# Store slots in a buffer of their own, and the next image's first halo rows issued before the last four stores

## The chip, the cores and the metric

One core of a Trainium2 chip runs the whole program. The metric is the device time of one execution in microseconds (us). The core has a matmul engine (TensorE, in the profile PE; its weight loads are PEld), a vector engine (VectorE, DVE), a scalar engine (ScalarE, ACT), a general one (GpSimd, POOL) and SyncE (SP), which here issues every DMA. Each runs its own instruction list in order, and they meet only at semaphores.

## The reference

`x` is 16 images of 16 channels of 512 x 512 float32. Two residual layers follow each other:

```
# layer 0: group norm, then a 3x3 convolution whose kernel is a routed mix of three experts
x = x + conv3x3_reflect(gn(x), sum_n softmax(mean(gn(x)) @ fc_w.T + fc_b)[n] * w_experts[n]) + bias
# layer 1: group norm, then a complex 3x3 convolution in the frequency domain
x = x + irfftn(complex_conv3x3(rfftn(gn(x)), w_real, w_imag) + b)
```

A 3x3 convolution needs, beside a strip of rows, the row above it and the row below it.

## The kernel before, in words

An image is cut into 64 strips of 8 rows (D = 8, NS = 64); a strip lies in SBUF as 128 partitions (16 channels x 8 rows) by 512 columns. The images are worked on one after the other, and of each image the first layer is done whole before the second. A loop over the first 15 images, in which the next image exists, is followed by a copy of its body for the last one. In an image there are four phases:

* **Route.** VectorE has collected the statistics of the image's 64 strips. It and TensorE turn them into the group norm and the routing (`route`), and VectorE mixes the three experts into the convolution weights `wc` (main taps) and `wh` (taps that reach into halo rows). TensorE fills its waits with matmuls whose result nobody reads (`keep_warm`, L396). For images after the first, `route` also holds the `unfold` of the last two strips of the image before (VectorE forms the output rows and writes them to the store slot `yt`, L808 to L813).
* **Conv.** 16 turns (IT) of four strips (UN). SP loads strips into `xs` (four slots), and, for each pair of strips, the rows above and below into `halo` (two slots, v = 0 and 1; six DMAs of 64 KB a pair, L283). GpSimd copies the reflected columns at the edges (`edges`, L355 to L361) once `x_loaded` and `halo_loaded` say that a pair has landed, and then raises `edges_ready`; TensorE waits for that at the head of a pair and starts with L440. ScalarE and VectorE fold the result into `x1` (SBUF holds the whole image).
* **A middle part**, in which the second layer's norm and its row terms are formed.
* **Mixing.** 16 turns of four strips. TensorE, VectorE and ScalarE form the second layer's output. SP here issues for each strip: the strip's mixing weights (L303), the store of the strip four back (L292, `store`), and the load of a strip of the *next* image (L310), whose statistics VectorE takes (L786). After the last turn SP has four stores left; between the second and the third it issues the next image's first four strips (`load_first`, L250), for which it waits until all statistics have been read.

The two halo slots and the two store slots share memory: `yt` is the second half of the tile `halo` (which is also lent to row terms of the middle part). So at the head of an image's conv SP waits until the last two stores have landed (`y_stored`), and only then issues the twelve DMAs that fill both halo slots. That wait and the branch for the first turn are in `conv_turn` of the SP program.

Of the kernel before, what the change touches and what calls it, by code (L numbers as in the profile page):

```python
# [29 lines left out]
P = 128  # L30
C = 16
W = 512
D = 8
NS = W // D
HW2 = W // 2
UN = 4
IT = NS // UN
# [29 lines left out]
def emit(nc, x, e_main, e_halo, bias, fcw, fcb, d_all, gf_raw, em, frow, trig, hmat, hmat16, modt, gavg, ghalo, ident, sel,  # L67
# [3 lines left out]
    with ExitStack() as ctx:  # L71
        def sb(name, shape, dt=F32):
            return ctx.enter_context(nc.sbuf_tensor(name, shape, dt))

        def sem(name):
            return ctx.enter_context(nc.semaphore(name))
# [3 lines left out]
        s = sdict  # L80
        x_loaded = [[sem(f"x_loaded{v}{w}") for w in range(2)] for v in range(2)]
        halo_loaded = [sem(f"halo_loaded{i}") for i in range(2)]
        w_loaded = [sem(f"w_loaded{i}") for i in range(UN)]
        w_stored = [sem(f"w_stored{i}") for i in range(2)]
        y_stored = [sem(f"y_stored{i}") for i in range(2)]
# [25 lines left out]
        xparts = sb("xparts", [P, 2, 3, W])  # L111
# [10 lines left out]

        halo = sb("halo", [P, 2, 2, HALO_W])
        hflat = halo[:].rearrange("k a b c -> k (a b c)")
        yt = hflat[:, 2 * W:4 * W].rearrange("k (a b) -> k a b", a=2)

        rf = hflat[0:NF, 0:3 * W].rearrange("k (t a b c) -> k t a b c", t=3, a=2, b=2)
        btf = hflat[:, 3 * W:4 * W].rearrange("k (a b c) -> k a b c", a=2, b=2)
# [1 line left out]
        xf = acc[:].rearrange("k t (a b c) -> k t a b c", a=2, b=2)  # L130
        yp = sb("yp", [P, 2, 2, 2, P])
        tmph = yp[:, :, 0]
        junk = sb("junk", [P, 2, HW2], mybir.dt.bfloat16)
        junk2 = sb("junk2", [P, 4, P], mybir.dt.bfloat16)
        bst = sb("bst", [P, NS, 6])
        ghalo_raw = bst[:].rearrange("k a b -> k (a b)")[:, 0:96]

# [5 lines left out]
        fsel = sb("fsel", [P, 2])  # L143
        bterm = sb("bterm", [P, 2, 2, P])
        ffull, flow = yp[:, 0], yp[:, 1]
        fhigh = yt[:, 0].rearrange("k (a b c) -> k a b c", a=2, b=2)
        sm = sb("sm", [P, 48])
        small = sb("small", [P, 12, NX])
        xsum = sb("xsum", [P, NS])
# [55 lines left out]
        def turns(eng, body, peel_first=False, peel_last=False):  # L205

            lo, hi = int(peel_first), IT - int(peel_last)
            if peel_first:
                body(0)
            with eng.Fori(lo, hi) as it:  # L210
                body(it)
            if peel_last:
                body(IT - 1)

        def settle(eng):

            eng.sem_inc(s["waits_passed"], 1)
# [3 lines left out]
        @block.sync  # L221
        def _(sp):
            sp.dma_start(biast[:], bias.rearrange("(c d) x -> d c x", d=D), allow_slow_non_contiguous=True).then_inc(
                s["consts_loaded"], 16)
            for dst, src in const_dmas:
                sp.dma_start(dst, src).then_inc(s["consts_loaded"], 16)

            for u in range(UN):
                sp.dma_start(xs[:, u // 2, u % 2, 1:1 + W], x5[0, u]).then_inc(x_loaded[u // 2][u % 2], 16)

            def weights_turn(it):
                for u in range(UN):
                    sp.wait_ge(s["wj_built"], it * UN + u + 3)
                    sp.dma_start(scratch[it * UN + u], wring[:, u % 2]).then_inc(
                        w_stored[u % 2], 16)
                    if not isinstance(it, int):

                        sp.wait_ge(s["stats_read"], it * UN + u + 1 + UN)
                        sp.dma_start(xs[:, u // 2, u % 2, 1:1 + W], x5[0, it * UN + u + UN]).then_inc(
                            x_loaded[u // 2][u % 2], 16)  # L240
            turns(sp, weights_turn, peel_last=True)
            for u in range(2):
                sp.wait_ge(w_stored[u], 16 * (NS // 2) + 16)

            def load_first(b):

                sp.wait_ge(s["stats_read"], b * NS + NS + 4)
                settle(sp)
                for u in range(UN):
                    sp.dma_start(xs[:, u // 2, u % 2, 1:1 + W], x5[b, u]).then_inc(x_loaded[u // 2][u % 2], 16)  # L250

            def image(b, more):
                def conv_turn(it):
                    first, last = isinstance(it, int) and it == 0, isinstance(it, int) and it == IT - 1
                    def load_x(u):

                        sp.wait_ge(s["conv_done"], b * NS + it * UN + u + 1)
                        settle(sp)
                        sp.dma_start(xs[:, u // 2, u % 2, 1:1 + W], x5[b, it * UN + u]).then_inc(
                            x_loaded[u // 2][u % 2], 16)  # L260

                    if first:

                        sp.wait_ge(s["y_done"], b * NS + 4)
                        for q in range(2):
                            sp.wait_ge(y_stored[q], b * (16 * NS // 2) + 16)
                        settle(sp)
                    for u in range(UN):
                        i = it * UN + u
                        if u % 2 == 0:  # L270
                            if not first:
                                sp.wait_ge(s["halo_done"], b * (NS // 2) + it * 2 + u // 2 - 1)
                                settle(sp)
                            inner = x[b, :, D * i + D - 1:D * i + D + 1] if isinstance(i, int) else x[b, :, bass.ds(D * i + D - 1, 2)]
                            if first and u == 0:
                                outer = x[b, :, 1:2 * D + 1:2 * D - 1]
                            elif last and u == UN - 2:
                                outer = x[b, :, W - 2 * D - 1:W - 1:2 * D - 1]
                            else:
                                outer = x[b, :, bass.ds(D * i - 1, 2, 2 * D + 1)]  # L280
                            for half, rows in ((0, outer), (64, inner)):
                                for t in range(3):
                                    sp.dma_start(halo[half + C * t:half + C * (t + 1), u // 2, :, 3 - t:3 - t + W],  # L283
                                                 rows).then_inc(halo_loaded[u // 2], 16)
                        if not first:
                            load_x(u)
                turns(sp, conv_turn, peel_first=True, peel_last=True)

                def store(b, i, slot):
                    sp.wait_ge(s["y_out_ready"], b * NS + i + 1 + 2)  # L290
                    settle(sp)
                    sp.dma_start(o5[b, i], yt[:, slot]).then_inc(y_stored[slot], 16)  # L292


                sp.wait_ge(s["conv_done"], b * NS + NS + 4)
                settle(sp)

                def mix_turn(it):
                    for u in range(UN):
                        i = it * UN + u  # L300

                        sp.wait_ge(s["y_done"], b * NS + i + 1)
                        sp.dma_start(wring[:, u], scratch[i]).then_inc(w_loaded[u], 16)  # L303

                        if not (isinstance(it, int) and it == 0):
                            store(b, i - 4, u % 2)
                        if more:

                            sp.wait_ge(s["stats_read"], b * NS + NS + i + 1)
                            sp.dma_start(xs[:, u // 2, u % 2, 1:1 + W], x5[b + 1, i]).then_inc(  # L310
                                x_loaded[u // 2][u % 2], 16)
                turns(sp, mix_turn, peel_first=True)
                store(b, NS - 4, 0)
                store(b, NS - 3, 1)
                if more:
                    load_first(b + 1)
                store(b, NS - 2, 0)
                store(b, NS - 1, 1)

            load_first(0)  # L320
            with sp.Fori(0, B - 1) as b:
                image(b, True)
            image(B - 1, False)
            for q in range(2):
                sp.wait_ge(y_stored[q], B * (16 * NS // 2) + 16)
# [837 lines left out]
```

## Time and profile before

| what | value |
|---|---|
| median of 3 runs (lowest, highest) | 9285.0 us (9277.84, 9285.94) |
| the profiled execution: its time, its span | 9292.59 us, 9290.8 us |
| PE, PEld, DVE busy | 86%, 53%, 88% of the span |
| ACT, POOL busy | 60%, 6% |
| mean granted TensorE clock | 0.969 of full speed |
| DMA | 1160.66 MB, mean 125 GB/s |
| the chain that ended last | PE 42%, DVE 37%, issue 12%, DMA 3%, DVE queue 2%, SP queue 2% |

Busy shares are means over phases of different nature. "Issue" is time in which an engine waited for nothing that the profile shows.

### The profile page before, as it was taken

What the parts mean: (1) busy time and instruction counts of PE and PEld (TensorE: products, weight loads), DVE (VectorE), ACT (ScalarE), POOL (GpSimd) and SP (SyncE); (2) the same over time, 40 slices, a digit from 0 to 9 for tenths busy, and PEclk for the clock granted to TensorE, in tenths of its full rate; (3) what the DMA queues carried; (4) which work ended last, traced back from release to release, by engine and by line L of the source; (5) the groups of instructions that cost most, each with busy time, mean ns of one, the idle gap of its engine ahead of it and who ended that gap; (6) DMA issues with size and microseconds to landing.
All of it is one profiled execution on the core that took longest, in us unless ns stands there. A gap on an engine that the chain in (4) does not pass through costs nothing.

```text
span 9290.8 us, 433191 instructions
## 1 busy us (share of the span) xinstructions
PE 8014.3 (86%) x159170; PEld 4956.6 (53%) x159170; DVE 8163.3 (88%) x25345; ACT 5550.4 (60%) x13698; POOL 572.0 (6%) x2725
## 2 busy tenths in 40 slices
PE   1989889898898988989889798897989889898898
PEld 0374554736547365473645637456374564736547
DVE  6898988989889898898988989888898888988889
ACT  1484664846648475583755737557484664846648
POOL 2100001010000100001000010000100001010000
PEclk9999999999999999999999999999999999999999
DMA  5454444544445444454444544445454454544533
GB/s 152 114 137 129 117 132 112 141 128 117 132 112 143 126 117 130 111 141 126 119 130 112 140 122 124 131 115 135 116 134 129 115 134 111 142 127 115 135 101 94
DMA packets 743466, 1160.66 MB, mean 125 GB/s; under 512 B 108632, under 2 KB 250856, under 8 KB 742968
## 3 DMA queue, kind: packets, MB, share of 16 engines
q1 hardware_dynamic: 743096, 1155.29, 47.3%
q8 instruction: 286, 4.69, 0.2%
q14 instruction: 84, 0.69, 0.0%
HBM read 878.03 MB, written 276.82 MB: 124 GB/s over the span
## 4 chain that ended last, share of the span: by engine, by line
PE 42%; DVE 37%; issue 12%; DMA 3%; DVEq 2%; SPq 2%; ACT 1%; POOL 1%; ACTq 0%; POOLq 0%
PE tps L448 10%; PE tps L440 9%; PE tps L452 8%; DVE xparts L996 7%; DVE yp L808 6%; PE tps L445 5%; DVE xparts L998 5%; DVE acc L986 4%; DVE acc L991 3%; DVE acc L990 3%; PE pj L429 3%; DVE bst L786 2%; DVE acc L985 2%; DVE halo L813 1%; PE tps L529 1%
## 5 line engine op out<-in xcount | busy, mean ns | idle before, releaser
L529 PE MATMUL tps<-wring,xparts 32*128 32x64 f32 x32768 | 1901.6, 295 | 838.2 <-DVE xparts L998 835.6
L529 PEld LDWEIGHTS tps<-wring,xparts 32*128 32x128 f32 x32768 | 1539.4, 188 | 1231.6 <-DVE xparts L998 895.8
L613 ACT ACTIVATE yp<-tps 128x256 f32<-128x256 f32 x1024 | 649.1, 634 | 1850.9 <-PE tps L452 1745.3
L536 PE MATMUL tps<-wring,xparts 32*128 32x64 f16 x98304 | 1694.0, 190 | 34.2 <-issue 33.7
L536 PEld LDWEIGHTS tps<-wring,xparts 32*128 32x128 f16 x98304 | 1647.9, 104 | 38.2 <-issue 38.0
L448 PE MATMUL tps<-xs,wc 128*128 128x512 f32 x2048 | 1125.1, 631 | 0.0
L684 ACT ACTIVATE tcols<-tps 128x1024 f32<-128x1024 f32 x1024 | 1033.8, 1010 | 97.0 <-PE tps L536 94.6
L642 ACT ACTIVATE xparts<-acc 128x512 f16<-128x512 f32 x1024 | 645.5, 630 | 717.8 <-DVE acc L986 717.8
L452 PE MATMUL tps<-xs,wc 128*128 128x512 f32 x2048 | 1044.6, 591 | 0.0
L440 PE MATMUL tps<-xs,wc 128*128 128x512 f32 x2048 | 984.0, 603 | 67.4 <-POOL halo L361 67.0
L900 DVE SCALAR_TENSOR_TENSOR junk<-x,tr 128x128 bf16<-128x128 f32 x4096 | 945.2, 286 | 0.0
L890 DVE SCALAR_TENSOR_TENSOR acc<-x,mod,acc 128x512 f32<-128x512 f32 x1024 | 769.8, 752 | 136.4
L884 DVE SCALAR_TENSOR_TENSOR x<-tps,sm,yp 128x256 f32 x1024 | 493.3, 482 | 429.2 <-ACT yp L613 303.8
L602 ACT ACTIVATE junk<-x,sm 128x256 bf16 x1024 | 491.4, 480 | 486.5 <-DVE x L886 486.5
L893 DVE SCALAR_TENSOR_TENSOR acc<-x,mod,acc 128x512 f32<-128x512 f32 x1024 | 763.7, 746 | 0.0
L448 PEld LDWEIGHTS tps<-xs,wc 128*128 128x128 f32 x2048 | 327.3, 188 | 762.9 <-issue 762.9
L808 DVE TENSOR_TENSOR yp<-yp,x 128x512 f32<-128x512 f32 x1024 | 700.4, 684 | 22.1 <-ACT yp L673 21.7
L996 DVE TENSOR_TENSOR xparts<-acc,xparts 128x512 f16<-128x512 f32 x1024 | 700.9, 684 | 2.5 <-ACT xparts L642 2.5
L786 DVE BATCH_NORM_STATS2 bst<-xs 128x512 f32 (+1 forms) x1024 | 702.8, 686 | 0.2 <-DMA xs<-in_x 0.2
L998 DVE TENSOR_TENSOR xparts<-acc,xparts 128x512 f16<-128x512 f32 x1024 | 700.6, 684 | 0.0
L440 PEld LDWEIGHTS tps<-xs,wc 128*128 128x128 f32 x2048 | 375.9, 190 | 591.0 <-issue 513.3
L452 PEld LDWEIGHTS tps<-xs,wc 128*128 128x128 f32 x2048 | 386.5, 189 | 492.5 <-issue 492.5
(209 smaller groups left out, 13882.9 us busy)
## 6 DMA issues: line engine op xcount, KB each, us to landing
xs<-in_x SPq DMA_DIRECT2D x2048, 256.0 KB, 4.2
out<-halo SPq DMA_DIRECT2D x1024, 256.0 KB
halo<-in_x SPq DMA_DIRECT2D x3072, 64.0 KB, 2.2
wring<-wj_scratch SPq DMA_DIRECT2D x1024, 128.0 KB, 4.1
wj_scratch<-wring SPq DMA_DIRECT2D x64, 128.0 KB, 2.4
x<-in_d_all SPq DMA_DIRECT2D x1, 1152.0 KB
x<-in_e_main SPq DMA_DIRECT2D x1, 576.0 KB
x<-in_e_halo SPq DMA_DIRECT2D x12, 24.0 KB
```

Of the source, the lines that this page charges most:

```text
L440: nc.tensor.matmul(cps[u], wc[:, 0], xs[:, u // 2, u % 2, 0:W], start=True, stop=False)
L448: one = nc.tensor.matmul(cps[w], wc[:, 1], xs[:, w // 2, w % 2, 1:1 + W], start=False, stop=False)
L452: nc.tensor.matmul(cps[w], wc[:, 2], xs[:, w // 2, w % 2, 2:2 + W], start=False, stop=True).then_inc(s["conv_done"], 1)
L529: nc.tensor.matmul(tps[:, o:o + 4 * C], xn[rows, v, sg, p], wplain[rows, u], start=True, stop=False)
L536: last = nc.tensor.matmul(tps[:, o:o + 4 * C], x16[rows, v, 1 + t, hs, sg, p], wmix[rows, u, t, hmv], start=False, stop=(t, n) == (1, 2))
L684: nc.scalar.activation(tcols[:, v].rearrange("k m (q n) -> k q m n", q=4), tps[:].rearrange("k (q m n) -> k q m n", q=4, n=2 * C)[:, :, 0: ...
L786: nc.vector.bn_stats(bst[:, i], xs[:, v, w, 1:1 + W]).then_inc(s["stats_read"], 1)
L808: tt(yp[:, v], yp[:, v], x1[:, i], ALU.add).then_inc(s["yr_ready"], 1)
L890: stt(acc[:, 1], xf, mod[:, 0, bass.ds(i, 1)], acc[:, 1], ALU.mult, ALU.add).then_inc(s["accc_done"], 1)
L900: last = stt(junk2[:, 2 * t + p], x1[:, i, 1, p], 1.0, tr[:, t, p], ALU.mult, ALU.mult, accum_out=sjt[:, 2 * t + p, u:u + 1])
L996: tt(x16[:, v, 1, 1], xf[:, 1], x16[:, v, 1, 0], ALU.subtract)
L998: tt(x16[:, v, 2, 1], xf[:, 2], x16[:, v, 2, 0], ALU.subtract).then_inc(s["x_ready"], 1)
```

## The change

The store slots `yt` become a tile of their own, and the memory for it comes from two scratch outputs that nobody reads (`junk`, `junk2`), which now lie in a part of `xparts` that the conv leaves unused. `fhigh` keeps its place in `halo`. Since halo slots are then free from the end of an image's conv on, save for the middle part, the six DMAs of a pair become a function `load_halos`. The twelve DMAs for the next image's first four strips are issued right after the last turn of the mixing, ahead of the last four stores; for the first image after `load_first(0)`. The waits for `y_done` and `y_stored` at the head of the conv fall away, and with them SP's first conv turn: turn 1 is written out, turns 2 to 14 are the loop, turn 15 is written out.

```diff
-        yt = hflat[:, 2 * W:4 * W].rearrange("k (a b) -> k a b", a=2)
+        yt = sb("yt", [P, 2, W])
...
-        junk = sb("junk", [P, 2, HW2], mybir.dt.bfloat16)
-        junk2 = sb("junk2", [P, 4, P], mybir.dt.bfloat16)
+        junk = xparts[:, 0, 0, 0:HW2].bitcast(mybir.dt.bfloat16).rearrange("k (a b) -> k a b", a=2)
+        junk2 = xparts[:, 0, 0, HW2:W].bitcast(mybir.dt.bfloat16).rearrange("k (a b) -> k a b", a=4)
...
-        fhigh = yt[:, 0].rearrange("k (a b c) -> k a b c", a=2, b=2)
+        fhigh = hflat[:, 2 * W:3 * W].rearrange("k (a b c) -> k a b c", a=2, b=2)
...
+            def load_halos(b, i, u, first, last):
+
+                inner = x[b, :, D * i + D - 1:D * i + D + 1] if isinstance(i, int) else x[b, :, bass.ds(D * i + D - 1, 2)]
+                if first:
+                    outer = x[b, :, 1:2 * D + 1:2 * D - 1]
+                elif last:
+                    outer = x[b, :, W - 2 * D - 1:W - 1:2 * D - 1]
+                else:
+                    outer = x[b, :, bass.ds(D * i - 1, 2, 2 * D + 1)]
+                for half, rows in ((0, outer), (64, inner)):
+                    for t in range(3):
+                        sp.dma_start(halo[half + C * t:half + C * (t + 1), u // 2, :, 3 - t:3 - t + W],
+                                     rows).then_inc(halo_loaded[u // 2], 16)
...
-                    if first:
-
-                        sp.wait_ge(s["y_done"], b * NS + 4)
-                        for q in range(2):
-                            sp.wait_ge(y_stored[q], b * (16 * NS // 2) + 16)
-                        settle(sp)
                     for u in range(UN):
                         i = it * UN + u
                         if u % 2 == 0:
-                            if not first:
-                                sp.wait_ge(s["halo_done"], b * (NS // 2) + it * 2 + u // 2 - 1)
-                                settle(sp)
...
-                        if not first:
-                            load_x(u)
-                turns(sp, conv_turn, peel_first=True, peel_last=True)
+                            sp.wait_ge(s["halo_done"], b * (NS // 2) + it * 2 + u // 2 - 1)
+                            settle(sp)
+                            load_halos(b, i, u, False, last and u == UN - 2)
+                        load_x(u)
+                for it in range(1, 2):
+                    conv_turn(it)
+                with sp.Fori(2, IT - 1) as it:
+                    conv_turn(it)
+                conv_turn(IT - 1)
...
                 turns(sp, mix_turn, peel_first=True)
+                if more:
+                    for u in (0, 2):
+                        load_halos(b + 1, u, u, u == 0, False)
                 store(b, NS - 4, 0)
                 store(b, NS - 3, 1)
...
             load_first(0)
+            for u in (0, 2):
+                load_halos(0, u, u, u == 0, False)
```

SP is the only engine whose order changes. Its rows before, from the last DMA of the mixing loop to the end of an image that has a next one (`ISA` is an address or register step, `[waits ...]` names the semaphores):

```order
L310 DMA xs<-in_x 128x1x512
L210 REGISTER_ALU
L210 COMPARE_AND_BRANCH
L292 DMA out<-halo 8x16x512 [waits y_out_ready] x2
L247 ISA
L250 DMA xs<-in_x 128x1x512 [waits stats_read]
L250 DMA xs<-in_x 128x1x512 x3
L292 DMA out<-halo 8x16x512 [waits y_out_ready] x2
L321 REGISTER_ALU
L321 COMPARE_AND_BRANCH
```

The same place in the changed program (its lines are five or more further down: L256 is the halo load, L264 `load_first`):

```order
L210 COMPARE_AND_BRANCH
L256 ISA
L256 DMA halo<-in_x 16x2x512 x3
L256 ISA
L256 DMA halo<-in_x 16x2x512 x3
L256 ISA
L256 DMA halo<-in_x 16x2x512 x3
L256 ISA
L256 DMA halo<-in_x 16x2x512 x3
L292 DMA out<-yt 8x16x512 [waits y_out_ready] x2
L264 DMA xs<-in_x 128x1x512 [waits stats_read]
L264 DMA xs<-in_x 128x1x512 x3
```

Twelve halo DMAs, which wait for nothing, now stand in SP's queue between the last strip load of the mixing and the four last stores.

The second place is the head of the loop over images, that is the start of an image's conv on SP, before:

```order
L321 UNCONDITIONAL_BRANCH
L321 ISA
L266 ISA [waits y_done]
L283 ISA [waits y_stored0,y_stored1]
L283 DMA halo<-in_x 16x2x512 x3
L283 ISA
L283 DMA halo<-in_x 16x2x512 x3
L283 ISA
L283 DMA halo<-in_x 16x2x512 x3
L283 ISA
L283 DMA halo<-in_x 16x2x512 x3
```

and in the changed program:

```order
L256 DMA halo<-in_x 16x2x512 x12
L326 UNCONDITIONAL_BRANCH
L326 ISA
L256 ISA [waits halo_done]
L256 DMA halo<-in_x 16x2x512 x3
L256 ISA
```

The waits for `y_done` and `y_stored` and the twelve DMAs behind them are gone from the loop; the first thing that SP waits for in an image is `halo_done`, TensorE's release of a halo slot. The twelve for the first image stand once ahead of the loop.

## Rows read from the trace of the kernel before

**Rows 1.** The page: the span.

```profile
span 9290.8 us, 433191 instructions
```

**Rows 2.** Waits: engine line (who waits) <- who ended it: us total, times, longest.

```profile
POOL xs L355 <- DMA halo<-in_x: 291.2, 31, 19.1
...
PE tps L440 <- POOL halo L361: 67.0, 42, 2.3
...
PE pstat L402 <- issue: 35.1, 15, 4.0
```

**Rows 3.** Chain of waits from the first image to the second: start us, us, what.

```profile
765.09 4.61 DMA out<-halo
...
772.28 2.31 DMA halo<-in_x
```

**Rows 4.** Timeline of PE there: start us, us, instruction [idle before it <- releaser].

```profile
758.53 0.48 PE L402 MATMUL pstat<-sm,g1m 128*128 128x1 f32 x2 [2.17 <-issue]
...
765.70 0.58 PE L410 MATMUL pstat<-fcwt,pmb 128*128 128x3 f32 x2 [3.93 <-DVE pmb L843]
...
771.45 2.53 PE L396 MATMUL pbf<-h 128*128 128x512 f16 x11
775.98 1.98 PE L440 MATMUL tps<-xs,wc 128*128 128x512 f32 x4 [2.00 <-POOL halo L361]
...
790.91 1.98 PE L440 MATMUL tps<-xs,wc 128*128 128x512 f32 x4 [1.98 <-POOL halo L361]
```

**Rows 5.** Timeline of SP's DMA queue there.

```profile
746.58 0.58 SPq L310 DMA_DIRECT2D xs<-in_x  x1
750.02 3.86 SPq L292 DMA_DIRECT2D out<-halo  x2
754.16 3.08 SPq L250 DMA_DIRECT2D xs<-in_x  x4
...
786.68 2.77 SPq L283 DMA_DIRECT2D halo<-in_x  x6
```

**Rows 6.** Timeline of DVE there.

```profile
752.97 0.69 DVE L786 BATCH_NORM_STATS2 bst<-xs 128x6 f32<-128x512 f32 x1
753.81 1.89 DVE L820 BATCH_NORM_AGGREGATE sm<-bst 128x2 f32<-128x384 f32 x1 [0.15 <-DVE bst L786]
...
762.78 0.43 DVE L812 TENSOR_TENSOR halo<-yp 128x256 f32<-128x256 f32 x1
...
771.92 0.15 DVE L870 SCALAR_TENSOR_TENSOR sm<-pstat,biast 128x1 f32<-128x1 f32 x1
```

**Rows 7.** Timeline of PE in the first image's route.

```profile
198.60 0.59 PE L410 MATMUL pstat<-fcwt,pmb 128*128 128x3 f32 x2 [1.47 <-DVE pmb L843]
...
204.35 2.53 PE L396 MATMUL pbf<-h 128*128 128x512 f16 x11
...
206.72 1.88 PE L440 MATMUL tps<-xs,wc 128*128 128x512 f32 x4
...
221.34 1.98 PE L440 MATMUL tps<-xs,wc 128*128 128x512 f32 x4 [1.77 <-POOL halo L361]
```

**Rows 8.** Timeline of POOL in the first image's route.

```profile
201.27 0.27 POOL L355 COPY xs<-xs 128x4 f32<-128x4 f32 x1 [9.99 <-DMA halo<-in_x]
```

**Rows 9.** Timeline of PE between later images.

```profile
1342.11 3.58 PE L440 MATMUL tps<-xs,wc 128*128 128x512 f32 x4 [1.90 <-POOL halo L361]
...
3049.06 4.18 PE L396 MATMUL pbf<-h 128*128 128x512 f16 x11
...
8762.15 1.98 PE L440 MATMUL tps<-xs,wc 128*128 128x512 f32 x4 [1.65 <-POOL halo L361]
```

**Rows 10.** Busy by stretch: from:to us, PE PEld DVE ACT POOL, clock, DMA share, GB/s.

```profile
756.00:758.00 2.00, 0.35 (x3) 0.00 (x0) 0.00 (x0) 1.59 (x4) 0.95 (x1) 1.00 0.97 301
...
1342.00:1346.00 4.00, 3.89 (x8) 1.18 (x12) 0.00 (x0) 0.00 (x0) 0.84 (x5) 0.57 0.13 38
```

**Rows 11.** Line L283: duration ns min/median/max of its issues.

```profile
L283 SPq DMA_DIRECT2D halo<-in_x x3072: 312/370/1535, 195.3 to 8971.5; - x192
```

More of the change, by code:

```diff
@@ L253, in conv_turn @@
                 def conv_turn(it):
-                    first, last = isinstance(it, int) and it == 0, isinstance(it, int) and it == IT - 1
+                    last = isinstance(it, int) and it == IT - 1
                     def load_x(u):
@@ L270, in conv_turn @@
                         if u % 2 == 0:
-                            if not first:
-                                sp.wait_ge(s["halo_done"], b * (NS // 2) + it * 2 + u // 2 - 1)
-                                settle(sp)
[L274 to L284, printed above, removed]
-                        if not first:
-                            load_x(u)
-                turns(sp, conv_turn, peel_first=True, peel_last=True)
+                            sp.wait_ge(s["halo_done"], b * (NS // 2) + it * 2 + u // 2 - 1)
[7 more added lines that the diff above has]
+                conv_turn(IT - 1)
                 def store(b, i, slot):
```

## The prediction

> **What bounds the kernel now.** I read the page first: the profiled execution spans 9290.8 us [rows 1], and its own time, 9292.6, is 7.6 us above the median of the runs. Differences are taken in the trace and subtracted from the median, 9285.0. Then the list of waits, for what a halo row can hold up. GpSimd waited 31 times for halo DMAs, 291 us in all, and TensorE waited 42 times, 67.0 us in all, at the head of a pair of strips for GpSimd's edge copies [rows 2]. GpSimd's waits cost nothing in themselves; TensorE's can. To see where the 42 lie I followed TensorE's timeline at each image. Thirteen stand at the first pair of an image after the first, from 2.00 us at 775.98 [rows 4] to 1.65 at 8762.15 [rows 9], together 25.0. Most others stand one turn later, at strip 4, as the 1.98 us at 790.91 [rows 4], and a few elsewhere.
>
> The chain of waits says what is behind the first kind: the last store issued (765.09) takes 4.61 us to land, to 769.70; SP then issues halo rows, whose last for a pair lands at 772.28 + 2.31 = 774.59 [rows 3]; GpSimd copies edges; TensorE starts at 775.98 [rows 4]. Meanwhile the convolution weights and the bias term were done at 772.07 [rows 6], and TensorE had only filler matmuls to finish. The reader is to see two strands that meet at L440: route (weights, then eleven filler matmuls) and store, halo, edges. The second arrives last in 13 of 15 images.
>
> **The change, part by part.**
>
> *The halo strand leaves the place.* In the first image no store is in the way, and the trace shows what then bounds the start: the eleven fillers start at 204.35 and L440 at 206.72, 2.37 us later with no wait [rows 7]. In the second image the same distance is 775.98 - 771.45 = 4.53 [rows 4]. Difference 2.16, where the row calls 2.00 a wait; and the first group of L440 takes 1.98 after a wait [rows 4], 1.88 without [rows 7]. So each wait is worth its own length plus 0.16 plus 0.10: 25.0 + 13 x 0.26 = 28.4 us. In the two images without such a wait the fillers ran at half clock (4.18 us for eleven at 3049.06 [rows 9] against 2.53 [rows 4]) and covered the halo strand; there I count nothing.
>
> *The clock.* In five of the thirteen images the granted clock fell to the lower of its two levels (1.2 instead of 2.4 GHz) just as the conv began, right behind the wait: the third image's stretch from 1342 to 1346 has a mean of 0.57 [rows 10], and its first L440 group took 3.58 us [rows 9] against 1.98 [rows 4]. 1.6 us each is 5 x 1.6 = 8.0. In none of the three images without the wait did it fall there. With fillers running into L440 the stretch ahead is busy, so I expect these five gone; only three images speak for it, so this term may be 0.
>
> *Twelve DMAs in front of the last stores.* Six halo DMAs take 2.77 us of SP [rows 5], so 0.46 each and 5.5 for twelve. SP has issued its last strip load by 746.58 + 0.58 = 747.2; the stores that followed at 750.02 [rows 5] now start at 752.7. They carry two covers. VectorE needs the first of them landed at L812, 762.78 [rows 6]: 752.7 + 0.7 + 4.6 for landing is 758.0, 4.8 spare. `load_first`, at 754.16, moves by about the 0.7 us by which the two stores now crowd it, to end near 757.9 instead of 754.16 + 3.08 = 757.2 [rows 5]; its strips are needed at 773.8, 15 us later. With those covers this part costs 0. If halo issues were slow the cover would go, see the rivals.
>
> *The last statistics.* The last strip load (746.58) is issued ahead of the twelve, its reader runs at 752.97, and the aggregate ends at 755.70, whereas TensorE's L402 starts at 758.53 [rows 4, 6]. So 2.8 us, and what the strip has in hand, are spare. Twelve halo DMAs of 64 KB are 0.77 MB, which at 301 GB/s [rows 10] is 2.6 us even if all went first. Cost 0.
>
> *GpSimd's ten edge copies* of the first two pairs move from behind 774.59 [rows 3] to about 759 to 762, when the strips have landed, beside VectorE's route. The first image has them beside route already: they start at 201.27 [rows 8], within L410 to the second fillers, 198.60 to 204.35, which is 5.75 us [rows 7]; the second image has none there and takes 765.70 to 771.45, 5.75 as well [rows 4]. So 0. The Trainium skill ("GPSIMD Engine Reference", section 1, Specifications) says that GpSimd shares its SBUF interfaces with VectorE and contends with instructions of two SBUF inputs, as `unfold` is. No row here shows VectorE losing time by it; by that rule the ten copies of some 0.2 us would cost at most 2 us an image, 30 us in all, and the sum would be near 6 us.
>
> *Strip 4.* The 1.98 us at 790.91 stay: the DMAs for it wait for TensorE's own release of the slot, so they move with its start. The first image, without the first wait, shows the same distance, 206.72 to 221.34 = 14.62, with 1.77 of waiting [rows 7], against 14.93 [rows 4].
>
> *Instruction fetch.* Between the last matmul of an image and L402 TensorE waits "for nothing", 35.1 us in 15 images, at most 4.0 [rows 2], 2.17 in the second [rows 4]: it jumps back to the head of its loop. DMA engines are 97% busy there [rows 10]. In the changed kernel two stores that were issued from 750.0 on come 3 us later, so more is queued. Bounds: 0, and all 15 at the longest, 15 x 4.0 - 35.1 = 25 us. I take 0.2 us an image, 3 us, near the lower bound, since the engines were as busy before.
>
> *The rest.* The first image and the last image's end do what they did; the scratch outputs are written in the same shapes to another address, 0; the fewer waits on SP free an engine that nobody waited for.
>
> Sum: 28.4 + 8.0 - 3 = 33.4 us less. From the median: 9285.0 - 33.4 = 9251.6, say 9252 (in a profile like this one's, 9259). That is 0.36%; what a measurement of this kernel can tell from no change is about 0.2%, 18.6 us.
>
> **The rivals.**
>
> *The wait goes, the clock doesn't change* (20%). For it: the clock falls at other places too, and the five were seen behind an idle stretch of 2 us, which does not say that this stretch made it fall. 28.4 - 3 = 25 us less: 9260.
>
> *The gain is spent on the fetch* (12%). The Trainium skill ("Runtime: NRT & Kernel Launch", Instruction fetch mechanics) says that a taken branch whose target isn't at hand forces a DMA fetch before execution goes on. The mechanism stands in rows without it: three of the 15 waits at L402 are 3.9 to 4.0 us, the others about 2, at a DMA share of 0.97. If the larger backlog makes all of them 4.0, 25 us of the gain go: 36.4 - 25 = 11 less, 9274. Against it: all 15 have the same DMA pattern and only three are long, which looks like something else than load.
>
> *The gain reappears at strip 4* (3%): if SP's later DMAs are bound by something absolute, TensorE waits 4 us at strip 4 instead of 2, 9285. Against it: the distance of 14.62 in the first image.
>
> *Slower* (5%). The twelve issues are slow. Their median is 0.37 us but the longest 1.54 [rows 11], and they now run while the mixing's own transfers are in flight. As long as twelve take under 5.5 + 4.8 = 10.3 us, 0.86 each, the first store lands before VectorE's L812. Beyond it, each us delays the second half of route, with 15 images. To be slower by 0.2% the delay must reach 33.4 / 15 + 18.6 / 15 = 3.5 us, so 13.8 us or 1.15 each. At the longest, 18.4 us, the delay is 8.1 an image: 122 - 33 = 88 us more, 9373. Against it: four loads of 256 KB went out in 3.08 us [rows 5] with the DMA engines nearly full, so SP did not stall there.
>
> **How the numbers follow.** Forecast 60% (9244 to 9258: the clock term between 5 and 11, the fetch term between 0 and 5); rivals 20, 12, 3 and 5. Low end: 28.4 + 8 and further drops of the clock after strip 4's wait that vanish (four were seen, 1.6 each): 43 less, 9242; rounded down by what the median itself moves, 9239. High end: between the clock rival and the fetch rival, 9271. That leaves out the two unlikely cases and about half of the fetch rival. Faster by over 0.2% are the forecast, the clock rival and a few of the fetch rival: 0.83. Within 0.2%: 0.12. Slower: 0.05.
>
> **What would show it.** In the changed kernel's waits, TensorE's L440 behind GpSimd should fall from 42 times and 67 us to about 29 and 41; the first L440 of each image should start 2.4 us after the eleven fillers (4 where these run at half clock), at full clock. SP's queue should show the twelve halo DMAs in 5.5 us before the stores, VectorE's L812 no wait for a store, L402's issue wait near 2. I would be wrong if that wait grows towards 4, if the halo issues take over 0.86 us, or if the strip 4 wait doubles.

## The result and the profile after

The changed kernel takes 9228.1 us (median of 6 runs, 9222.85 to 9249.41) against 9285.47 (9277.72 to 9311.99) for the kernel before: ratio 0.9939, 95% interval 0.9925 to 0.9952. It is 57 us faster, outside my range and 1.7 times the 33 that I forecast. Its profiled execution took 9226.05 us.

The page and the waits of the changed kernel (its lines are five further down: L445 is L440 of before, L366 is L361, L407 is L402):

```profile
span 9224.2 us, 433112 instructions
```

```profile
PE tps L541 <- issue: 45.8, 32, 4.0
...
PE pstat L407 <- issue: 32.0, 15, 3.8
PE tps L445 <- POOL halo L366: 26.2, 31, 1.7
```

The wait of L541 (L536 of before) lies in the mixing. It was 33.7 us in the first profile of before and 47.9 in the second, so nothing is read from it. TensorE's waits for GpSimd's edge copies fell from 67.0 us to 26.2 [rows 2]. My forecast was 41: the 25 us at the heads of the images account for the fall to 42, and something else took 16 more. TensorE's timeline from the first image to the second:

```profile
767.68 2.53 PE L401 MATMUL pbf<-h 128*128 128x512 f16 x11
770.06 1.88 PE L445 MATMUL tps<-xs,wc 128*128 128x512 f32 x4
...
776.40 1.88 PE L445 MATMUL tps<-xs,wc 128*128 128x512 f32 x4
...
784.01 1.98 PE L445 MATMUL tps<-xs,wc 128*128 128x512 f32 x4 [1.10 <-POOL halo L366]
```

The conv starts 2.38 us after the fillers, with no wait; it was 4.53 [rows 4]. The wait at strip 4 is 1.10, where it was 1.98 [rows 4], and that I had not forecast. SP's queue there:

```profile
745.37 5.60 SPq L256 DMA_DIRECT2D halo<-in_x  x12
751.16 1.57 SPq L292 DMA_DIRECT2D out<-yt  x2
753.00 2.86 SPq L264 DMA_DIRECT2D xs<-in_x  x4
759.94 2.10 SPq L292 DMA_DIRECT2D out<-yt  x2
```

The twelve halo DMAs took 5.60 us, as costed from [rows 5], and the stores behind them held nobody up.

To see where the 57 us lie I cut every image at TensorE's own marks (the first L402, the eleven fillers, the starts of pairs 1, 2, 3 and 5 of the conv, the first L494 and the first L529, by the lines of before) and summed each stretch over the 16 images. Each number is a sum of differences of starts in TensorE's timeline. Both kernels were profiled twice (e6 and e7 below are the second profiles), and e1, e8 and e2 are experiments that are told below:

```
us, sum over 16 images    before  again  after  again     e1     e8     e2
route, to the fillers      197.8  198.7  197.6  200.4  199.0  198.2  198.6
fillers to pair 1           68.2   69.3   41.0   44.2   68.8   69.4   44.1
pair 1 to 2                111.0  112.7  101.5  101.5  110.8  109.5  101.5
pair 2 to 3 (strip 4)      131.5  132.8  117.3  119.8  120.1  120.9  133.9
pair 3 to 5                230.2  228.5  223.6  223.6  223.6  223.6  233.4
pair 5 to the conv's end  3373.2 3367.7 3368.1 3366.2 3398.7 3383.1 3377.8
middle part                191.7  185.6  188.9  184.4  195.9  192.8  192.9
mixing                    4793.3 4794.8 4793.7 4800.9 4795.5 4807.5 4799.0
sum                       9096.9 9089.9 9031.8 9040.9 9112.4 9104.9 9081.1
```

By the means of the two profiles each, the sum falls by 57: 26 between the fillers and pair 1, 10 in pair 1, 14 ahead of pair 3, 6 behind it. Between two profiles of one kernel the middle part differs by up to 6 us and the mixing by up to 12 (e1 and e8 are one kernel too); nothing is read from them.

### The profile page after: what moved, and what is told of

It reads as the page before. It is cut to its first block, busy times and chain, and to the rows that moved or that the text cites. A ratio compares the mean times of both kernels' runs of the same rounds, so it can differ in the third digit from the quotient of the medians.

```text
span 9224.2 us, 433112 instructions
## 1 busy us (share of the span) xinstructions
PE 7991.9 (87%) x159170; PEld 4956.1 (54%) x159170; DVE 8158.7 (88%) x25345; ACT 5549.4 (60%) x13698; POOL 578.2 (6%) x2725
## 4 chain that ended last, share of the span: by engine, by line
PE 43%; DVE 37%; issue 12%; DVEq 2%; DMA 2%; SPq 2%; ACT 1%; POOL 1%; ACTq 0%; POOLq 0%
PE tps L453 10%; PE tps L445 9%; PE tps L457 8%; DVE xparts L1001 7%; DVE yp L813 6%; PE tps L450 5%; DVE xparts L1003 5%; DVE acc L991 4%; DVE acc L996 3%; DVE acc L995 3%; PE pj L434 3%; DVE bst L791 2%; DVE acc L990 2%; DVE yt L818 1%; PE tps L534 1%
## 5 line engine op out<-in xcount | busy, mean ns | idle before, releaser
L541 PE MATMUL tps<-wring,xparts 32*128 32x64 f16 x98304 | 1695.6, 190 | 46.0 <-issue 45.8
L541 PEld LDWEIGHTS tps<-wring,xparts 32*128 32x128 f16 x98304 | 1649.1, 104 | 51.0 <-issue 50.6
L445 PE MATMUL tps<-xs,wc 128*128 128x512 f32 x2048 | 967.6, 595 | 26.9 <-POOL halo L366 26.2
L905 DVE SCALAR_TENSOR_TENSOR xparts<-x,tr 128x128 bf16<-128x128 f32 x4096 | 943.1, 285 | 0.0
L607 ACT ACTIVATE xparts<-x,sm 128x256 bf16 x1024 | 491.6, 480 | 485.9 <-DVE x L891 485.9
L445 PEld LDWEIGHTS tps<-xs,wc 128*128 128x128 f32 x2048 | 377.5, 189 | 535.6 <-issue 440.8
```

What stands on the lines that cost most here:

```text
L445: nc.tensor.matmul(cps[u], wc[:, 0], xs[:, u // 2, u % 2, 0:W], start=True, stop=False)
L541: last = nc.tensor.matmul(tps[:, o:o + 4 * C], x16[rows, v, 1 + t, hs, sg, p], wmix[rows, u, t, hmv], start=False, stop=(t, n) == (1, 2))
L905: last = stt(junk2[:, 2 * t + p], x1[:, i, 1, p], 1.0, tr[:, t, p], ALU.mult, ALU.mult, accum_out=sjt[:, 2 * t + p, u:u + 1])
```

## The experiments

All comparisons are ratios to the kernel before on the same chip. There its median was 9294.9 to 9297.0, some 10 us above the 9285.5 of the first comparison, so times are compared through ratios.

**Is strip 4 the written-out turn?** The diff gives SP's conv turn 1 constant strip numbers; before, it was the first pass of the loop and its addresses came from a register. e1 does that alone, e2 undoes it alone.

```diff
# e1, on the kernel before
-                turns(sp, conv_turn, peel_first=True, peel_last=True)
+                conv_turn(0)
+                conv_turn(1)
+                with sp.Fori(2, IT - 1) as it:
+                    conv_turn(it)
+                conv_turn(IT - 1)
# e2, on the changed kernel
-                for it in range(1, 2):
-                    conv_turn(it)
-                with sp.Fori(2, IT - 1) as it:
+                with sp.Fori(1, IT - 1) as it:
```

Expected of e1:

> The kernel before, with SP's conv turn 1 written out with constant strip numbers (as in the change) instead of being the first pass of the loop; the shared memory and the wait for the last two stores stay. Theory A (the written-out turn lets SP issue the strip loads for strip 4 and 5 about 0.3 us earlier, GpSimd's copies then miss a VectorE instruction, and the wait at strip 4 shrinks): the distance from the second to the third pair of strips falls from 131.5 us over 16 images to about 117, the clock no longer falls behind it (6.5 us), the first wait stays; about 20 us faster than before, 9265. Theory B (the wait at strip 4 shrank because the first wait was gone): the distance stays near 131, time as before, 9285.

Expected of e2:

> The changed kernel, with SP's conv turn 1 put back into the loop (turns 1 to 14). Theory A: the distance from the second to the third pair rises back from 117 us to about 131 over 16 images, some drops of the clock behind it return, and the time is 15 to 20 us above the changed kernel, near 9245 to 9248; the first wait stays gone. Theory B: the distance stays near 117 and the time at 9228.

Measured: e1 0.9995 (0.9986 to 1.0004), e2 0.9968 (0.9955 to 0.9981). The stretches speak for theory A (the written-out turn shortens the wait at strip 4) both ways. In e1 the strip 4 stretch falls to 120.1 and the next to 223.6 although the first wait is still there; in e2 they are 133.9 and 233.4 although it is gone. Theory B (the wait shrank because the first wait was gone) falls. The time of e2, 30 us below before, is close to what I had forecast for the whole change; the other 27 us come with the written-out turn. But e1 as a whole gained nothing, which A had put at 20: the conv behind pair 5 took 25 us more than before in its profile. That profile is e1's slowest run, 17 us above its median, so its 25 is probably high; the ratio, by which nothing was gained, rests on twelve runs.

The first image shows how the turn does it, since there both kernels start the conv without a wait. GpSimd in the first image of the changed kernel, whose conv starts at 205.41:

```profile
205.41 1.88 PE L445 MATMUL tps<-xs,wc 128*128 128x512 f32 x4
...
219.36 1.98 PE L445 MATMUL tps<-xs,wc 128*128 128x512 f32 x4 [1.11 <-POOL halo L366]
```

```profile
217.33 0.20 POOL L360 COPY xs<-xs 128x4 f32<-128x4 f32 x1 [13.72 <-DMA xs<-in_x]
...
218.38 0.18 POOL L365 COPY halo<-halo 16x2 f32<-16x2 f32 x1
218.60 0.63 POOL L366 COPY halo<-halo 16x2 f32<-16x2 f32 x1
```

and of the kernel before, whose conv starts at 206.72 [rows 7]:

```profile
218.96 0.19 POOL L355 COPY xs<-xs 128x4 f32<-128x4 f32 x1 [13.83 <-DMA xs<-in_x]
...
220.00 0.55 POOL L360 COPY halo<-halo 16x2 f32<-16x2 f32 x1
220.59 0.63 POOL L361 COPY halo<-halo 16x2 f32<-16x2 f32 x1
```

with VectorE beside it:

```profile
219.75 0.76 DVE L890 SCALAR_TENSOR_TENSOR acc<-x,mod,acc 128x512 f32<-128x512 f32 x1
220.43 0.74 DVE L893 SCALAR_TENSOR_TENSOR acc<-x,mod,acc 128x512 f32<-128x512 f32 x1
```

SP's queue there, in the changed kernel and then in the kernel before (L273 and L259 are the strip loads):

```profile
209.58 2.70 SPq L256 DMA_DIRECT2D halo<-in_x  x6
212.61 1.51 SPq L273 DMA_DIRECT2D xs<-in_x  x2
```

```profile
210.98 2.75 SPq L283 DMA_DIRECT2D halo<-in_x  x6
214.13 1.59 SPq L259 DMA_DIRECT2D xs<-in_x  x2
```

Counted from the start of the conv, SP has issued the second strip load at 8.71 us instead of 9.00. What differs in its program there is that strip numbers are constants and not computed from a register ahead of each DMA. The strips have landed and the copies begin at 11.92 us instead of 12.24. That is 0.3. It also brings the last copy but one to 12.97, just ahead of VectorE's instruction at about 13.0; before, it started at 13.28, inside that instruction, and took 0.55 instead of 0.18: it ended at 220.55, 0.04 behind the instruction's end at 220.51. So 0.3 us became 0.67: 14.62 to 13.95 from the start of the conv to pair 3.

**Is e1's missing gain chance?** e8 is e1 again, e6 and e7 are the changed kernel and the kernel before again.

> The kernel before with turn 1 written out once more; its first profile was its slowest run, with 25 us more in the later turns of the conv than the kernel before. Theory A: the 11 and 7 us at strip 4 are gained again and this profile shows the later turns near 3380 us, ratio near 0.998 to 0.999. If the written-out turn costs in the later turns what it gains at strip 4, they are near 3390 us again and the ratio is 1.000.

> The changed kernel once more, beside the others on the same chip, for a second profile: no wait at the first L445, second to third pair near 117 us over 16 images, no drop of the clock in the first turn, ratio to before 0.994. If the parts read from one profile were chance, the second to third pair or the drops differ here.

> The kernel before once more, for a second profile: some 13 waits of about 1.9 us at the first L440 of an image, drops of the clock behind about five of them and behind three or four of the waits at strip 4 of 1.98 us, second to third pair near 131 us. If the drops are chance they are found elsewhere or not at all.

Measured: e8 1.0002 (0.9993 to 1.0011), e6 0.9944 (0.9931 to 0.9956), e7 one run of 9284.84. e6 and e7 repeat every stretch of the first profiles ahead of pair 5 within 3.2 us, so the parts are no chance. e8 again gains 11 and 6 us around strip 4 and again has no gain in all. In the later turns I looked up every pair that came more than 0.5 us later than the fastest of its place in the 16 images: 12 and 6 in the profiles of before (16 and 8 us), 12 and 5 in those of after (14 and 7), 23 and 12 in e1 and e8 (38 and 19). Behind e1's 23, nineteen directly had the same thing some 8 us ahead: an instruction fetch, and a strip load of SP whose issue was stretched; the other four were the pair right behind such a one, late by the clock, or a stretched halo issue. One of them, in e1, SP's queue and then TensorE (L444 is L440):

```profile
7254.92 2.85 SPq L283 DMA_DIRECT2D halo<-in_x  x6
7258.14 2.30 SPq L259 DMA_DIRECT2D xs<-in_x  x2
```

```profile
7266.99 3.62 PE L444 MATMUL tps<-xs,wc 128*128 128x512 f32 x4 [2.30 <-POOL halo L365]
```

The two loads took 2.30 us where two take about 1.5; in the window from 7257 to 7260 the DMA view lists

```profile
q8 instruction: 1, 0.02, 2.3%
```

By the means of two profiles late pairs took 28 us in e1 and e8 against 12 before, 16 more, about what strip 4 gave. That is read from two profiles each. Why the fetches meet the loads more often there, and not in the changed kernel with the same loop, stays open, and with it whether the written-out turn is worth anything in a kernel that keeps the first wait.

**Does the early place matter?** e3 keeps the separate memory and moves the call of `load_halos(b + 1, ...)` from before `store(b, NS - 4, 0)` to behind `store(b, NS - 1, 1)`.

> The changed kernel, with the twelve halo DMAs issued behind the last two stores instead of ahead of the last four; only the memory is separate, so that nobody waits for the stores to land. SP should issue them from 4 us before the fillers on, the first pair landing some 2 us before the fillers end. If what mattered is the wait for the landing of the stores, the time is that of the changed kernel, 9228, with no wait at the first L445. If the early place matters too, a wait returns there and the time lies between 9228 and 9285.

Measured: 0.9940 (0.9925 to 0.9956). In e3 the halo DMAs start at 762.99, and the conv at 770.82 with no wait:

```profile
760.70 2.09 SPq L292 DMA_DIRECT2D out<-yt  x2
762.99 14.68 SPq L256 DMA_DIRECT2D halo<-in_x  x18
```

```profile
768.45 2.53 PE L401 MATMUL pbf<-h 128*128 128x512 f16 x11
770.82 1.88 PE L445 MATMUL tps<-xs,wc 128*128 128x512 f32 x4
```

So the place ahead of the stores is worth nothing that can be measured; what counts is that nobody waits for a store to land.

**Do the fillers bound the start now?** e4 has `keep_warm(5)` for `keep_warm(11)` ahead of the conv.

> The changed kernel with 5 instead of 11 filler matmuls ahead of the conv. If these fillers are what bounds the start of the conv now, with the weights done about 1.4 us before they end, the start moves up by 1.2 us in an image: 16 x 1.2 = 19 us faster than the changed kernel, 9209. If the fillers are what keeps the clock up, drops return at the start of the conv at 1.6 us each, up to 26 us, and the time is 9228 or above.

Measured: 0.9939 (0.9924 to 0.9954). The starts do move up by 1.3 us in each of 14 images, as forecast, but the time doesn't. One drop of the clock came behind strip 4 (1.6 us), and in two images the fillers ran at half clock up to the start; the rest of the difference lies in the middle part and the mixing, where profiles of one kernel scatter as much. Unsettled: given both intervals, e4's and the changed kernel's, 0 fits, and the 19 us lie at the edge.

**Can SP's order do more?** e5 issues, in every conv turn, three halo DMAs of a pair, its two strip loads, then the other three.

```diff
-                            load_halos(b, i, u, False, last and u == UN - 2)
+                            load_halos(b, i, u, False, last and u == UN - 2, (0,))
                         load_x(u)
+                        if u % 2:
+                            load_halos(b, i - 1, u - 1, False, last and u == UN - 1, (1,))
```

> The changed kernel with another order on SP in the conv turns: three of a pair's halo DMAs, then its two strip loads, then the other three halo DMAs. Theory A says that the strip 4 wait follows the issue of the second strip load, which now goes out about 1 us earlier (6.5 to 7 us behind the start of the conv instead of 8.2): the distance from the second to the third pair falls from 117 us to about 104 to 108, later waits for GpSimd's copies mostly vanish too, and the time is 15 to 28 us below the changed kernel. If instead GpSimd's collisions with VectorE set the wait whatever the loads do, the distance stays above 115 and the time within 5 us of the changed kernel.

Measured: 1.0050 (1.0037 to 1.0063), slower than before, where I had forecast a gain. The strip 4 stretch fell to 112.6, short of the 104 to 108 of theory A, and the turns from pair 5 on took 130 us more: TensorE's waits there became 106.0 us in 219 (L447 is L440):

```profile
PE tps L447 <- POOL halo L368: 106.0, 219, 2.0
```

Now the last halo DMAs stand behind a wait for TensorE's second strip and land last: GpSimd's wait at the head of a pair ends with a halo DMA 481 times, where in the changed kernel it ends with a strip load 496 times. e10 has this order for strips 4 and 5 alone:

> The changed kernel with the order of e5 (three halo DMAs, two strip loads, three halo DMAs) for the one pair of strips 4 and 5 alone, where it took the distance from the second to the third pair to 113 us; what cost 130 us there were the later pairs, whose last halo DMAs then came last. Theory A: distance 112 to 114, the rest as in the changed kernel, about 5 us faster than it, ratio 0.9935. If the delayed halo DMAs push the next pair too, the two turns behind (third to fifth pair) rise above 224 us and nothing is gained.

Measured: 0.9937 (0.9924 to 0.9951); the strip 4 stretch is 111.2, the next 223.6, as theory A had it, and the waits are

```profile
PE tps L448 <- POOL halo L369: 13.7, 23, 2.3
```

The 6 to 8 us are there in the stretch and too small to be seen in the ratio. e9 writes out all of SP's conv turns.

> The changed kernel with all of SP's conv turns written out with constant strip numbers. Theory A: every strip load goes out 0.2 to 0.3 us earlier, so the later turns have more in hand when one of SP's issues is stretched by an instruction fetch; the conv from the fifth pair on falls from 3367 us (two profiles) to about 3360, ratio 0.993 to 0.994. If SP's longer program brings more fetches that meet its DMA issues, the later turns take 3375 or more and the ratio is 0.995 or above.

Measured: 0.9948 (0.9935 to 0.9962); the conv from pair 5 on took 3372.4 us, not the 3360 of theory A, with 15 late pairs, no fewer than in the changed kernel. In this kernel constants help where something waits for SP, at strip 4, and nothing shows that they help elsewhere. No version beats the changed kernel by more than the measurement can tell.

## Why the prediction was wrong

* **The halo strand at the head of the image.** Forecast 28.4 us with its 0.10 of pipeline fill; measured 26.2 between the fillers and pair 1 (means of two profiles) and some 1.3 of fill. Right, and e3 shows that it is the wait for the landing that counted.
* **The clock.** Forecast 8.0; pair 1 to 2 fell by 10.3, of which 1.3 is the fill, so 9. Drops right behind the first wait: 5 and 6 in two profiles of before, 5 and 4 in e1 and e8, which keep the wait, none in the seven kernels and profiles (after, e6, e2, e3, e5, e9, e10) that don't have it. The term that I called doubtful was real.
* **Strip 4: "the 1.98 us at 790.91 stay".** This is the step that failed. I costed it at 0 and wrote that its DMAs move with TensorE's release, which is so; but I read the diff's new loop as a matter of form. The written-out turn took 14 us ahead of pair 3. The same drop in the clock that I knew from the first wait also stood behind the strip 4 waits of 1.98 us: 4 and 3 in the profiles of before, 6 in e2, none in the changed kernel, e1, e8 or e3, whose waits there are shorter; that is 6 us more (pair 3 to 5). Together 20 of the 24 us that I missed. e2, the change without it, came out 30 us below before, against the 33.4 of my sum. What is not settled is that e1 and e8 show the two stretches and no gain in time.
* **The instruction fetch.** I took 3 us off; L402's issue wait went from 35.1 to 32.0 us, and from 34.6 to 33.6 in the second pair of profiles. So that term had the wrong sign, and with 4 to 6 us it makes up the rest of what I missed. The sign holds beyond these: the wait is 34.1 us or less in the seven profiles with the halo DMAs ahead of the stores, and 34.6 or more in before, e7, e1, e8 and e3, where they stand behind. The backlog that I feared was not there: in the 2 us ahead of L402 the DMA share is 0.81 (753.7 to 755.7), against 0.98 before (756.5 to 758.5), and only behind L402, from 756 to 758, does it reach 1.04. Nor do the long waits follow the load: in both kernels they are those of images 5, 9 and 13, at 4.00, 3.94 and 3.94 us before and 3.77, 3.76 and 3.76 after. What those images have in common stays open.
* **Covers.** VectorE's L812 waited for no store, `load_first` and the statistics were in time. GpSimd's copies at the new place: 0.65 us for one of 0.18 beside `unfold`, whose instructions kept their 0.68. GpSimd paid, VectorE did not. The Trainium skill ("GPSIMD Engine Reference", section 1) says that the two contend for SBUF when a VectorE instruction has two SBUF inputs; the trace agrees, with the loss on GpSimd's side alone. The 30 us that I had put on it by that rule did not come (from 33.4 they would have left 3, not the 6 that I wrote):

```profile
759.78 0.65 POOL L361 COPY halo<-halo 16x2 f32<-16x2 f32 x1
```

```profile
758.20 0.68 DVE L813 TENSOR_TENSOR yp<-yp,x 128x512 f32<-128x512 f32 x1
...
759.71 0.68 DVE L813 TENSOR_TENSOR yp<-yp,x 128x512 f32<-128x512 f32 x1
```

* **The rivals.** None came about, and none of my three signs of being wrong showed: L402's wait did not grow towards 4 us, the twelve halo issues took 0.47 each, and the strip 4 wait shrank. The range was too narrow because all unknown costs were placed in the steps that I had named.

## What to carry to other kernels

When a change rewrites a loop around the step it means to change, cost the rewriting too: here a turn written out with constants issued its DMAs 0.3 us earlier, and that counts if the first consumer of the loop is waiting for them. A short wait of the matmul engine can cost its length and a drop of the clock besides, here 1.98 and 1.6 us; count both. If a buffer is shared between something that must land and something that is to be fetched, separating the memory may be all of that gain, wherever the fetch is then put, as in e3.

## What was unexpected of the hardware

* Behind the waits at strip 4 of 1.98 or 1.99 us the clock fell in 4 of 5 images of the first profile of before, in 3 of 5 of the second and in 6 of 10 of e2; behind the shorter ones there (1.79 us or less) it never fell in these three. A wait of 1.98 thus cost up to 3.6 us. The length alone doesn't decide: at the first pair, in e8, it fell behind a wait of 1.88 and not behind one of 2.22. e5 shows the reverse: 219 waits of 0.5 us on average brought two drops in the whole conv phase of 16 images.
* An instruction fetch in flight could stretch SP's issue of a strip load from 0.55 us to between 1.05 and 1.83, and in e1 the pair that needed it came 0.9 to 2.5 us late. Not every fetch did. But in the first profile of before, of the 960 strip loads of the convs, the 773 with no fetch within 3 us took 0.65 us at most, and all 25 above 0.9 us had a fetch that started within the 0.75 us before them. 63 issues had such a fetch there; in e5's order six had, and none took longer than 0.66.
* GpSimd's small copies of 0.18 us are held up by VectorE instructions with two SBUF inputs. In the first profile of before 324 copies started inside one with over 0.2 us of it left, and 320 of them ended 0.04 to 0.05 us behind its end; the other four had started within 0.04 us of its start and took 0.18. Inside L884, one of whose inputs is in PSUM, they took 0.18 to 0.19. So whether a copy starts 0.05 us ahead of such an instruction or 0.25 behind its start decides 0.4 us.
